# Transposes into f16 tiles as transposing DMA transfers in an attention and soft-MoE block

## What was changed

The three groups of f16 transposes, and the copies behind them, are gone from TensorE, ScalarE and VectorE. SyncE issues one transposing transfer per chunk for each: the stack of q and k (16 blocks of 128x128, 512 KB), z (4 blocks) and xn (4 blocks), from tile to tile in the on-chip memory. z is split into its two f16 parts on VectorE with tokens on the partitions, ahead of the transfer. Waits on the banks f0, f1 and b0 go with the transposes. SyncE's slots are written out in full, without a hardware loop. The core of the diff:

```diff
+                def transpose_stack(i, c):
+                    b, j = c // TC, c % TC
+                    sp.wait_ge(hl_ready, per_slot(i, 3 * c + 3, 3))
+                    if b >= 2 and j == 0:
+                        sp.wait_ge(sc_ready, per_slot(i, 8 * TC * (b - 1), 8))
+                        sp.wait_ge(gate_ready, per_batch(i, 2 * (b - 1), 2))
+                    sp.dma_start_transpose(stack[:, b % 2, :, :, j * P:(j + 1) * P].rearrange("p e a n -> p (e a) n"),
+                                           hl[:, c % 2, :, :, :].rearrange("p h a d -> p (h a d)")).then_inc(stack_loaded[j], 16)
+                def transpose_z(i, c):
+                    sp.wait_ge(z_split, per_slot(i, 2 * c + 2, 2))
+                    if c >= 2:
+                        sp.wait_ge(qk_ready, per_slot(i, c - 1))
+                    sp.dma_start_transpose(zT[:, c % 2, :, :, :].rearrange("p a k n -> p (a k) n"),
+                                           z_parts[:, c % 2, :, :].rearrange("p a d -> p (a d)")).then_inc(zT_loaded[c % 2], 16)
+                def transpose_xn(i, c):
+                    sp.wait_ge(xn_split, per_slot(i, 2 * c + 2, 2))
+                    if c >= 2:
+                        sp.wait_ge(log_ready, per_slot(i, c - 1))
+                    sp.dma_start_transpose(xnT[:, c % 2, :, :, :].rearrange("p a k n -> p (a k) n"),
+                                           xn_parts[:, c // TC % 2, c % TC, :, :].rearrange("p a d -> p (a d)"))\
+                        .then_inc(xnT_loaded[c % 2], 16)
                 def slot(i, s):
...
+                    if chunk_ok(s - 6):
+                        transpose_xn(i, s - 6)
+                    if chunk_ok(s + 4):
+                        transpose_stack(i, s + 4)
                     if chunk_ok(s + 10) and s + 10 >= 4:
                         load_x(i, s + 10)
+                    if chunk_ok(s + 8):
+                        transpose_z(i, s + 8)
...
-                slots(sp, slot, FIRST, LAST)
+                for s in range(FIRST, LAST + 1):
+                    slot(None, s)
...
-                        for pair in range(PAIRS):
-                            parts = hl[:, c % 2, side * H + 2 * pair:side * H + 2 * pair + 2, :, :].rearrange("p h a d -> p (h a d)")
-                            last = nc.tensor.transpose(bank[:, pair * P:(pair + 1) * P], parts, ident16[:])
...
-                    for k in range(KC):
-                        last = nc.tensor.transpose(f0[:, k * P:(k + 1) * P], z[:, c % 2, k * P:(k + 1) * P], ident[:])
...
-                                last = nc.tensor.transpose(xnT_bank(c)[:, at * P:(at + 1) * P],
-                                                           xn_parts[:, c // TC % 2, part, c % TC, k * P:(k + 1) * P], ident16[:])
...
-                        nc.vector.tensor_copy(stack[:, b % 2, side, :, j * P:(j + 1) * P],
-                                              bank.rearrange("p (a n) -> p a n", n=P)).then_inc(stk_copied[side], 1)
...
+                    nc.vector.tensor_copy(z_parts[:, c % 2, 0, :], z[:]).then_inc(z_split, 1)
+                    dve.wait_ge(z_split, per_slot(i, 2 * c + 1, 2))
+                    nc.vector.tensor_tensor(z_parts[:, c % 2, 1, :], z[:], z_parts[:, c % 2, 0, :], ALU.subtract).then_inc(z_split, 1)
```

More of the change, by code:

```diff
@@ L113, in seq_block_kernel @@
         rstd = sb("rstd", [P, 4])
-        z = sb("z", [P, 2, D])
-        zT_hi, zT_lo = sb("zT_hi", [P, 2, KC, P], F16), sb("zT_lo", [P, 2, KC, P], F16)
+        z = sb("z", [P, D])
+        z_parts = sb("z_parts", [P, 2, 2, D], F16)
+        zT = sb("zT", [P, 2, 2, KC, P], F16)
         sd_v = sb("sd_v", [P, 4])
@@ L149, in seq_block_kernel @@
         xn = sb("xn", [P, D])
-        xn_parts = sb("xn_parts", [P, 2, 2, TC, D], F16)
+        xn_parts = sb("xn_parts", [P, 2, TC, 2, D], F16)
         xss = sb("xss", [P, 2, 2])
@@ L171, in seq_block_kernel @@
         b0 = ps("b0", [P, 512])
-        f0h, f1h = f0[:, :].bitcast(F16), f1[:, :].bitcast(F16)
         TAIL = NCH
-        LOGITS_TAIL, WO_TAIL, XN_TAIL, LOGT_TAIL = TAIL - 6, TAIL - 4, TAIL + 1 - 6, TAIL + 1 - 7
+        LOGITS_TAIL, WO_TAIL, LOGT_TAIL = TAIL - 6, TAIL - 4, TAIL + 1 - 7
         def wo_bank(c):
@@ L183, in logits_bank @@
             return coll_ps[:, 0:ES] if c >= LOGITS_TAIL else b0[:, 0:ES]
-        def xnT_bank(c):
-            bank = score_ps[0][:, 1, 0:KC * P] if c >= XN_TAIL else b0[:, 0:KC * P]
-            return bank.bitcast(F16)
         def logT_bank(c):
@@ L193, in seq_block_kernel @@
         const_loaded, wqk_loaded, weight_loaded = sem("const_loaded"), sem("wqk_loaded"), sem("weight_loaded")
-        zT_split, v_shifted, wqk_split, wv_split = sem("zT_split"), sem("v_shifted"), sem("wqk_split"), sem("wv_split")
+        z_split, v_shifted, wqk_split, wv_split = sem("z_split"), sem("v_shifted"), sem("wqk_split"), sem("wv_split")
         xn_split, mu_split, squares_ready = sem("xn_split"), sem("mu_split"), sem("squares_ready")
@@ L204, in seq_block_kernel @@
         stats, z_ready, rstd_ready = sem("stats"), sem("z_ready"), sem("rstd_ready")
-        zT_ready, zT_copied = sem("zT_ready"), sem("zT_copied")
+        zT_loaded = [sem(f"zT_loaded{k}") for k in range(2)]
         qk_ready, qk_copied = sem("qk_ready"), sem("qk_copied")
@@ L210, in seq_block_kernel @@
         qn_ready, hl_ready, v_gated, gatek_ready = sem("qn_ready"), sem("hl_ready"), sem("v_gated"), sem("gatek_ready")
-        stk_ready = sem("stk_ready")
-        stk_copied = [sem("stk_q_copied"), sem("stk_k_copied")]
+        stack_loaded = [sem(f"stack_loaded{k}") for k in range(TC)]
+        xnT_loaded = [sem(f"xnT_loaded{k}") for k in range(2)]
         sc_ready, sig_done, pv_done = sem("sc_ready"), sem("sig_done"), sem("pv_done")
@@ L218, in seq_block_kernel @@
         xn_step, xrn_ready, xss_clamped = sem("xn_step"), sem("xrn_ready"), sem("xss_clamped")
-        xnT_ready, xnT_copied = sem("xnT_ready"), sem("xnT_copied")
         log_ready, log_step = sem("log_ready"), sem("log_step")
@@ L256, in seq_block_kernel, with stacks_loaded, stack_of, zT_of @@
         FIRST, LAST = -10, NCH + 11
-        SCALAR_STACKS = 4
+        SCALAR_SPLIT = 4
+        def stacks_loaded(eng, i, b):
+            for k in range(TC):
+                eng.wait_ge(stack_loaded[k], per_batch(i, 16 * (b + 1), 16))
+        def stack_of(i, c):
+            return stack_loaded[c % TC], per_batch(i, 16 * (c // TC + 1), 16)
+        def zT_of(i, c):
+            return zT_loaded[c % 2], times(i, 16 * (c // 2 + 1), 16 * LOOP_SLOTS // 2)
         def hold_wait():
@@ L294, in as_comb @@
             return ap.rearrange("p (k n) -> p k n", k=KC)
-        xn_places = [as_rows(xn_parts[:, k, :, :, :].rearrange("p a t d -> p (a t d)").bitcast(F32)) for k in range(2)]
+        xn_places = [as_rows(xn_parts[:, k, :, :, :].rearrange("p t a d -> p (t a d)").bitcast(F32)) for k in range(2)]
         x1_places = [x1_stack[:, 0], x1_stack[:, 1], xn_places[0], xn_places[1],
@@ L355, in load_x @@
                     if c >= 4:
-                        sp.wait_ge(zT_ready, per_slot(i, c - 3))
+                        sp.wait_ge(z_ready, per_slot(i, c - 3))
                     sp.dma_start(xs[:, k, :], x_rows[bass.ds(per_slot(i, c * P, P), P), :]).then_inc(x_loaded[k], 16)
@@ L535, in sigmoid @@
                                              bias=-THRESH * SHARP, scale=SHARP).then_inc(sig_done, 1)
[L537 to L541, removed]
                 def split_first(c):
                     if c >= 2:
-                        act.wait_ge(stk_ready, 2 * (c - 2) + 2)
+                        act.wait_ge(*stack_of(None, c - 2))
                     act.wait_ge(qn_ready, c + 1)
@@ L572, in slot @@
                         sigmoid(i, s, 1)
[L573 to L582, removed]
                     c = s - 7
@@ L601, in slot @@
                         nc.scalar.activation(sqg[:, 0:2 * D], qk[:, c % 4, :], ACT.Square).then_inc(squares_ready, 1)
-                    if 0 <= s + 4 < SCALAR_STACKS:
-                        copy_key_stack(s + 4)
                     if attn:
@@ L639, in slot @@
                         sigmoid(i, s, 3)
[L640 to L647, removed]
+                    if 0 <= s + 5 < SCALAR_SPLIT:
                         split_first(s + 5)
@@ L698, in scores @@
                     if j == 0 and u == 0:
-                        for side in range(2):
-                            pe.wait_ge(stk_copied[side], per_slot(i, TC * (b + 1)))
+                        stacks_loaded(pe, i, b)
                     for t in range(2):
@@ L742, in misc_may_start @@
                 def misc_may_start(i, s):
-                    if chunk_ok(s + 4):
-                        pe.wait_ge(stk_copied[1], per_slot(i, s + 5))
+                    if chunk_ok(s + 6):
+                        pe.wait_ge(qk_copied, per_slot(i, s + 7))
                     else:
@@ L747, in misc_may_start @@
                         misc_emptied(i, s - 2)
```

(82 more changed lines are left out.)

## The program it belongs to

```python
# attention: 16 heads of 16, sigmoid in place of softmax
q = l2norm(heads(x_norm @ Wq)); k = l2norm(heads(x_norm @ Wk)); v = heads(x @ Wv)
resonance = sigmoid((q @ k.T - THRESH) * SHARP)
modulation = resonance * gate_q[..., :, None] * gate_k[..., None, :]
x = layernorm(x + merge(modulation @ v) @ Wo + bo)
# soft mixture: 16 experts with 16 slots each
xn = layernorm(x) * gamma + beta
logits = l2norm(xn) @ l2norm(mu)               # (b, n, e, s)
dispatch = softmax(logits, over tokens); combine = softmax(logits, over e and s)
slot_in = dispatch.T @ xn                      # per batch
slot_out = gelu(slot_in @ w1 + b1) @ w2 + b2   # per expert
x = layernorm(x + combine @ slot_out)
```

## The kernel as it stood

| engine | busy us | share of the span |
|---|---|---|
| TensorE matmuls (PE) | 974.9 | 87% |
| VectorE (DVE) | 810.7 | 72% |
| ScalarE (ACT) | 804.7 | 72% |
| GpSimd (POOL) | 711.1 | 63% |

### Its profile

The page is one execution under the profiler, slowest core; times in us unless marked ns, Lnnn a source line. Parts: engine busy times, 40 slices in busy tenths (PEclk is TensorE's granted clock), DMA queues, the critical chain, the costliest instruction groups (busy, mean ns, idle before and its releaser), DMA issues. The chain is left out here.

```text
span 1122.9 us, 23546 instructions
## 1 busy us (share of the span) xinstructions
PE 974.9 (87%) x7188; PEld 471.2 (42%) x7188; DVE 810.7 (72%) x2477; ACT 804.7 (72%) x1244; POOL 711.1 (63%) x1016
## 2 busy tenths in 40 slices
PE   5589999899999899989998999999999896466883
PEld 3333334444444344434443444444444333244763
DVE  5676888878787778777877787878787544523676
ACT  1488878888888879787978797979797985331244
POOL 3987788777777677767777777777777222300232
PEclk7899999999999999999999999999999998677897
DMA  3000011011111111111111111111101103616796
GB/s 97 15 20 29 30 34 31 24 38 40 39 39 39 41 39 39 39 41 39 39 39 36 39 39 39 39 39 38 30 29 35 29 30 87 203 58 239 258 381 225
DMA packets 73939, 74.72 MB, mean 67 GB/s; under 512 B 11472, under 2 KB 71632, under 8 KB 73680
## 3 DMA queue, kind: packets, MB, share of 16 engines
q1 hardware_dynamic: 63024, 63.55, 17.9%
q10 hardware_dynamic: 10784, 9.58, 2.6%
HBM read 43.75 MB, written 29.36 MB: 65 GB/s over the span
## 5 line engine op out<-in xcount | busy, mean ns | idle before, releaser
L534 ACT ACTIVATE res<-score 128x1024 f32<-128x1024 f32 x512 | 498.5, 1044 | 108.9 <-PE score L708 108.6
L423 POOL TENSOR_TENSOR rn<-sums,minus_half 128x32 f32<-128x32 f32 x64 | 363.1, 5673 | 106.4 <-DVE sums L1159 106.4
L725 PE MATMUL coll_ps<-res,vpad 128*32 128x512 f32 x2048 | 268.3, 603 | 0.0
L708 PE MATMUL score<-stack 64*128 64x512 f16 x1024 | 169.6, 385 | 41.4 <-ACT res L534 35.7
L423 POOL TENSOR_TENSOR xrn<-xss,minus_half 128x1 f32<-128x1 f32 x64 | 46.2, 722 | 119.5 <-DVE xss L1249 119.5
L708 PEld LDWEIGHTS score<-stack 64*128 64x128 f16 x1024 | 37.7, 93 | 197.0 <-ACT res L534 154.3
L1213 DVE TENSOR_TENSOR y<-b,xr 128x256 f32<-128x256 f32 x60 | 25.5, 425 | 104.2 <-PE b L835 104.2
L1139 DVE COPY stack<-f 128x1024 f16<-128x1024 f16 x124 | 79.9, 684 | 21.2 <-PE f L767 20.4
L1513 POOL TENSOR_TENSOR orstd<-ovar,minus_half 128x4 f32<-128x4 f32 x16 | 16.5, 1033 | 109.8 <-DVE ovar L1549 104.3
L767 PE MATMUL f<-ident,hl 128*128 128x128 f16 x1024 | 71.3, 220 | 8.4 <-DVE zT_lo L1120 3.6
L1495 ACT ACTIVATE res<-qk,oshift,orstd 128x256 f32<-128x256 f32 x64 | 33.2, 589 | 62.0 <-POOL oshift L1516 40.5
(11 more groups left out here) (217 smaller groups left out, 2117.3 us busy)
## 6 DMA issues: line engine op xcount, KB each, us to landing
xs<-in_L_attn_x_dram SPq DMA_DIRECT2D x64, 128.0 KB, 2.1
xr<-in_L_attn_x_dram SPq DMA_DIRECT2D x64, 128.0 KB, 2.1
x_scratch<-x SPq DMA_DIRECT2D x64, 128.0 KB, 1.8
combine_scratch<-combT SPq DMA_DIRECT2D x32, 256.0 KB, 2.5
out_dram<-res ACTq DMA_DIRECT2D x16, 512.0 KB, 5.0
slot_out_scratch<-res SPq DMA_DIRECT2D x32, 128.0 KB
coll<-slot_out_scratch SPq DMA_DIRECT2D x16, 256.0 KB, 7.2
logit<-x_scratch SPq DMA_DIRECT2D x6, 512.0 KB, 5.4
```

What stands on the lines that cost most here:

```text
L423: return nc.gpsimd.tensor_tensor(dst, src, minus_half[:, 0:n], ALU.pow)
L534: nc.scalar.activation(res[:, u, 2 * t:2 * t + 2, :], score_ps[t][:, :, :], ACT.Sigmoid, bias=-THRESH * SHARP, scale=SHARP).then_inc(sig_d ...
L708: last = nc.tensor.matmul(score_ps[t][:, odd, :], stack[rows, b % 2, 1, pair, k * P:(k + 1) * P], stack[rows, b % 2, 0, pair, :], start=Tr ...
L725: last = nc.tensor.matmul(coll_ps[32 * q:32 * q + 32, :], vpad[:, b % 2, k, pair, HD * odd:HD * odd + 2 * HD], res[:, 2 * (w // 2) + q // ...
```

## Timing with the edit

New time over old: 0.9771, so faster.

The kernel after takes 1102.08 us (median; 1098.3 to 1104.83), the kernel before 1126.21 us: ratio 0.9771, 95% interval 0.975 to 0.9793. It is faster by 2.3%. The profiled span fell from 1122.9 to 1096.1 us.

| stretch, us | before | after | difference |
|---|---|---|---|
| start, to the first weighted sum | 71.2 | 71.7 | +0.5 |
| pipeline, first to last weighted sum | 869.8 | 826.3 | -43.5 |
| drain, to the last logits | 44.9 | 58.2 | +13.2 |
| experts and output | 137.0 | 140.0 | +3.0 |

A forecast was written before the change was run, and what follows sets the result against it. The prediction took TensorE to set the pace in the pipeline's 64 slots: 1127 us, minus 83 us there, plus 15 us for start and drain, gives 1059 us, 8 times in 10 between 1020 and 1600 us.

The forecast's parts named there:

- The wrong step: In the pipeline's 64 slots, 1.3 us of the 1.95 us of transposes per slot become gain, 83 us in all.
- TensorE's relief as the source of the gain: In the pipeline TensorE sets the pace; its work falls to about 11.5 to 12 us per slot, ScalarE staying below.
- The length of a slot: In the attention pipeline before the change, one slot takes 14.3 us, from 1120 weighted-sum matmuls in 500 us.
- The price of the transfers: Per pipeline slot, 192 pieces per engine at 51 ns need 9.8 us, about 12 with today's traffic, just below the slot.
- strongest rival: In the pipeline a transposing piece costs two packet times: 19.7 us a slot plus about 2 plain, time near 1600 us.
- Start and drain: Outside the pipeline's steady part, chains of single chunks where transfers replace transposes and copies give back some 15 us.

## Looking back

### Why the prediction was right in direction and wrong in size

**What sets the outcome.** The change takes three groups of transposes off TensorE, 6.3 us of its time in every batch of four slots, and the batch became only 3.0 us shorter (56.6 to 53.6 us). TensorE's idle time in a batch grew by 1.7 us, and its half clock took up to 1.1 us more. Most of this stands in two places. In the fourth slot of a batch TensorE has to wait for ScalarE, which runs 6.1 us of softmax exponentials and table loads ahead of its sigmoids; the old transposes filled that wait. In the first slot behind each return of the hardware loop TensorE now waits 3.1 to 3.2 us for the dispatch weights from VectorE, which itself stands 2.6 to 2.8 us there, and at these three places nothing was gained (31.07 us before, 31.39 after, for the two slots around a return). With 16 idle transposes put back into the fourth slot alone the kernel took 1094.3 us, 8 us less than the kernel after; with the same 16 in the third slot it took 1117.1 us, 15 us more. With the burst's table loads left out it took 1065.4 us.

**The wrong step.** "I count 1.3 us of 1.95 per slot: 64 x 1.3 = 83 us." The pipeline became 43.5 us shorter, 0.68 us per slot. Both numbers of the step were too large. The 1.95 us are busy time, in which a matmul counts to its modelled end while the next has already begun; from start to start, without waits, the transposes took 1.57 us a slot. And of that, 0.75 us came off a slot in the steady part of the pipeline (slots 12 to 59), 0.43 us became idle time, and up to 0.29 us went to the lower clock; 0.1 us is not accounted for. The prediction did say that part would turn into waits between scores and sigmoids, but it spread that evenly over the slots and kept two thirds as gain, a share for which it had no row. By place in the batch 0.20, 0.89, 1.21 and 0.71 us came off the four slots. It looked at TensorE's mean busy share, 69.55 of 72 us, and not at which wait stood behind each group of transposes. A busy share near 1 does not show that each piece of work in it is paid for.

**A term that was left out: the clock.** Behind the new idle time the granted clock fell to half in places: 0.65 in the 4 us behind the wait of a fourth slot, 0.95 over 72 us where it was 1.00. Over the pipeline this adds up to 17.2 us of full-clock time, a ceiling for its cost. In the fourth slots the cost can be read: five of eleven ran at 0.89 and took 15.6 to 16.1 us, the others 14.75 at full clock; with the 16 idle transposes put back, all eleven took 14.75 us at full clock. The Trainium skill, in "TensorE: Matmul & The Clock Gate", section "Why this matters for your kernels", says that long idle gaps between bursts of matmuls bring the clock back to half rate. The trace agrees behind the loop's returns, where each of the three waits of 3.1 to 3.2 us went with a fall. In the fourth slots the clock fell in some batches behind waits that are shorter than the gap which that section warns of, 1.26 and 0.53 us, and there the measurement decides.

**TensorE's relief as the source of the gain: right.** With all of its transposing time put back and everything else of the change kept, the kernel took 1134.5 us, 0.5% more than before, and 34.4 of the pipeline's 43.5 us were gone. The other 9.1 us stand in the fourth slot, which waits for ScalarE; that they are ScalarE's spared copies fits, but no run isolates it.

**The length of a slot: right for its stretch.** It was put at 14.3 us from 1120 matmuls in 500 us; slots 12 to 59 took 14.15 us each. The mean over the whole pipeline is 13.6 us, since its first twelve slots took 12.1 us, and these gained only 0.40 us each; the prediction multiplied by all 64.

**The price of the transfers: right side, too high.** The prediction took 51 ns for each piece of 256 B, 9.8 us per slot, from the packets of before, and as its strongest rival twice that, with 1600 us. A piece costs 21.4 ns, 4.1 us per slot, and from 300 to 800 us TensorE waits less than 1 us for a transfer. The rival is far off. Both took the price of a packet of 1008 B for a piece of 256 B. The Trainium skill, in "Advanced Engine Details and Errata", section "X-Bar Transpose (TRN2)", says that transposing transfers are as fast as regular ones, and gives 350 to 400 GB/s. The trace shows less: 256 B in 21.4 ns on 16 engines are 191 GB/s, where the plain packets of before, 1008 B in 51 ns, are 316 GB/s. As the two differ in size, no run here tells the cost of transposing from that of small pieces.

**Start and drain: right in size by luck, wrong in cause.** 15 us were set down for the latency of single transfers; start and drain lost 13.7 us. Nearly all of it is one wait of 18 us for a transfer of xn that stood on SyncE's queue behind the loads of the experts' weights. With those loads issued behind the last xn transfer the drain took 43.3 us, less than the 44.9 before the change, and the kernel 1093.4 us; the experts and the output took 8.9 us longer then. Swapping the order in one slot alone only moved the wait to the next chunk (1101.5 us).

What stays open: the first slot behind each return of the hardware loop. Its wait for the dispatch weights is read from the trace and was not isolated by a run, and nothing on record shows why VectorE stands there, or why TensorE, which stood 1.5 to 1.7 us at the return before, no longer does. The 3.0 us more in the experts' part were not looked into.

### What to carry to other kernels

Before counting work taken off the busiest engine as gain, look at what that engine waits for right behind it, slot by slot: work that stands in front of a wait is free, and removing it can cost clock. Put spare work of TensorE where it waits and not where it doesn't; the same 15 us was worth -8 or +15 us by its place alone, the clock's part included. Look at single slots and not only at their mean: the mean of the first slots hid three long ones among nine that gained. A transfer that has become part of a compute chain must not share a queue with bulk loads issued ahead of it.

### What the hardware showed beyond the expected

- A transposing transfer between on-chip tiles lands 2.4 us after its issue for 4 blocks of 128x128 f16 and 4.4 us for 16, so each further block costs about 0.17 us; SyncE is held about 1.2 and 2.0 us by the issue.
- Short waits can be followed by half clock: 1.26 and 0.53 us, close together, were followed by 0.65 of the full clock over 4 us in one batch, and by 1.00 in another. With transposes of a constant tile in the wait, 0.43 and 0.53 us were left, and the clock stayed at 1.00 in all eleven fourth slots from 15 to 55, where it had stayed in six of eleven.
- At the return of a hardware loop VectorE stood 2.6 to 2.8 us, in the kernel before and in the kernel after. Why is not shown.
